# A chunked delta rule and eight experts on one core: the last tile without its state update, its output in another PSUM bank, weight conversions in other tiles

**Profile.** How to read it: one execution, slowest core, us unless ns; L and a number is a source line. 1 busy time by engine, 2 the same in 40 slices (tenths; PEclk the granted TensorE clock), 3 DMA queues, 4 the chain that set the end, 5 groups by cost and what they waited for, 6 DMA issues and landing times. The chain is left out here.

```text
span 460.3 us, 20119 instructions
## 1 busy us (share of the span) xinstructions
PE 360.7 (78%) x8139; PEld 289.0 (63%) x8139; DVE 285.1 (62%) x627; ACT 191.4 (42%) x445; POOL 242.0 (53%) x292
## 2 busy tenths in 40 slices
PE   0989899771867999999854612799999999999980
PEld 0556666541656787777643512589989989987760
DVE  2797779973334577777665889346576576564440
ACT  3486777411434787677634510222322322311110
POOL 1252236994599533555505302637787776775221
PEclk9999999965765899999755555699999999999996
DMA  5843436352626653887501410203433433334111
GB/s 205 260 143 118 154 124 166 120 175 70 130 63 206 186 153 103 236 251 227 175 3 55 143 82 10 78 11 61 62 53 63 55 60 53 46 44 50 22 14 13
DMA packets 39121, 48.85 MB, mean 106 GB/s; under 512 B 12790, under 2 KB 34886, under 8 KB 38808
## 3 DMA queue, kind: packets, MB, share of 16 engines
q1 hardware_dynamic: 29178, 29.80, 21.4%
q0 software_dynamic: 9888, 18.29, 18.7%
HBM read 30.05 MB, written 16.45 MB: 101 GB/s over the span
## 5 line engine op out<-in xcount | busy, mean ns | idle before, releaser
L1709 POOL DMA_INDIRECT out<-yo,give x39 | 68.0, 1743 | 48.3 <-DVE yo L1681 38.4
L1564 PE MATMUL ps<-xs,w_up 128*128 128x256 f16 (+1 forms) x552 | 78.0, 260 | 2.2 <-issue 2.2
L1621 ACT ACTIVATE xb<-xs 64x256 f16<-64x256 f16 (+1 forms) x23 | 8.8, 384 | 130.5 <-DVE xs L1644 130.5
L1564 PEld LDWEIGHTS ps<-xs,w_up 128*128 x552 | 53.1, 98 | 12.5 <-issue 3.4
L1688 POOL DMA_INDIRECT row<-d_x,take x39 | 39.1, 1003 | 35.4 <-DVE take L1435 23.8
L1681 DVE TENSOR_SCALAR yo<-ps,slot_gate 128x192 f32<-128x192 f32 x39 | 14.8, 414 | 49.7 <-PE ps L1584 49.7
L1673 DVE TENSOR_TENSOR hl<-hw,hh 128x512 f16<-128x512 f32 (+1 forms) x69 | 42.5, 616 | 2.4
L1584 PE MATMUL ps<-pjh,hh 128*128 x234 | 42.7, 250 | 0.4 <-DVE hl L1673 0.4
L1584 PE MATMUL ps<-pjh,hl 128*128 x234 | 42.4, 249 | 0.0
L1584 PE MATMUL ps<-pjl,hh 128*128 x234 | 42.4, 248 | 0.0
L1564 PE MATMUL ps<-xb,w_up 66*128 66x256 f16 (+1 forms) x138 | 36.0, 261 | 0.0
(11 more groups left out here) (249 smaller groups left out, 914.8 us busy)
## 6 DMA issues: line engine op xcount, KB each, us to landing
pjs<-wproj POOLq DMA_DIRECT2D x6, 576.0 KB, 7.7
d_kv<-kvw SPq DMA_DIRECT2D x8, 384.0 KB, 2.5
d_pt<-w_up SPq DMA_DIRECT2D x16, 192.0 KB, 2.5
kvt<-d_kv SPq DMA_DIRECT2D x16, 192.0 KB
pt<-d_pt SPq DMA_DIRECT2D x16, 192.0 KB, 2.7
x_sb<-wfc POOLq DMA_DIRECT2D x6, 384.0 KB, 4.9
fcs<-wfc POOLq DMA_DIRECT2D x6, 384.0 KB, 4.4
w_up<-wfc SPq DMA_DIRECT2D x4, 384.0 KB, 5.5
```

Source lines behind the costliest of these rows:

```text
L1564: last = nc.tensor.matmul(ps[:, NP * u + m // 2, (m % 2) * n:(m % 2 + 1) * n], w[k][:, m * 128:(m + 1) * 128], x, start=(k == 0), stop=(k ...
L1709: nc.gpsimd.indirect_dma_start(out, bass.IndirectOffsetOnAxis(ap=give[:, at:at + 1], axis=0), yo[s % YB][:, half, :], None, compute_op=ALU ...
```

**Timings so far.**

| | us |
|---|---|
| median of 3 runs | 466.21 |
| the runs | 466.21, 462.42, 466.90 |
| the profiled execution, its own time | 462.43 |
| its span, first to last instruction | 460.3 |
| mean granted clock of TensorE | 0.859 of 2.4 GHz |

**Task.**

```python
def step(S, inp):
    qi, ki, vi, bi = inp
    kk = jnp.einsum('bhid,bhjd->bhij', ki, ki)
    T = eye + jnp.where(strict, bi[..., :, None] * kk, 0.0)
    rhs = bi[..., None] * (vi - jnp.einsum('bhcd,bhde->bhce', ki, S))
    U = jax.scipy.linalg.solve_triangular(T, rhs, lower=True)
    qk = jnp.einsum('bhid,bhjd->bhij', qi, ki)
    O = jnp.einsum('bhcd,bhde->bhce', qi, S) + jnp.einsum('bhij,bhje->bhie', jnp.where(incl, qk, 0.0), U)
    S_new = S + jnp.einsum('bhcd,bhce->bhde', ki, U)
    return (S_new, O)
...
x = x + (t + o @ Wo)          # t: the normalised tokens
```

**Modification.** Five edits in one. PE leaves out `k_u` in tile 15. The turned output of tile 15 goes to bank 6, so that `turn_o(15)` waits for nothing in bank 7, while `project(15)`, whose y stays in bank 7, now waits for `y_out` of tile 14. `high_at` and `low_at` give the conversions to other tiles: ACT does `(0,)`, `(1, 2)`, `(3,)` in tiles 0 to 2, then `expert_high(c+1)`, and nothing in tile 15; DVE does nothing in tile 0, then `(0,)`, `(1,)`, `(2, 3)`, then `expert_low(c)`. Nothing is left behind tile 15. Expert 2 is loaded by SP in the first stage at b = 6, once all residuals are made, into `x_sb` and the end of `pjh`; POOL issues expert 3 in tile 3 and experts 4 to 7 in its tiles 6, 8, 10 and 12, before in 9, 11, 13 and 15. POOL no longer makes a `kx` for tile 15.

```diff
-        STAGED, KA = 2, 6
-        early_fc = [w_up[2 + e][:, 2:E, :].rearrange("p e n -> p (e n)").bitcast(f32) for e in range(STAGED)]
-        early_pj = [pjl[:, 2 * e + 1:2 * e + 3, :].rearrange("p e n -> p (e n)").bitcast(f32) for e in range(STAGED)]
+        STAGED, KA = 3, 6
+        early_fc = [w_up[2 + e][:, 2:E, :].rearrange("p e n -> p (e n)").bitcast(f32) for e in range(2)]
+        early_fc.append(x_sb[:, :, :].rearrange("p t c -> p (t c)")[:, 0:3 * HID])
+        early_pj = [half[:, first:first + 2, :].rearrange("p e n -> p (e n)").bitcast(f32)
+                    for half, first in ((pjl, 1), (pjl, 3), (pjh, E - 2))]
...
-                    for e in range(STAGED):
+                    for e in range(2):
                         load_expert(sp, e, early_fc[e], early_pj[e], staged[e])
...
                     for b in range(B):
+                        if b + 2 == B:
+                            sp.wait_ge(t_added, ONE + B)
+                            load_expert(sp, 2, early_fc[2], early_pj[2], staged[2])
...
+            def o_bank(c):
+
+                return 6 if isinstance(c, int) and c == NC - 1 else 7
...
-                if e >= 2 + STAGED:
+                if e >= 4:
                     eng.wait_ge(fs_hi, 4 * (e - 1))
                     eng.wait_ge(fs_lo, 3 * (e - 1))
...
-                        if c >= KA:
+                        if KA <= c < NC - 1:
...
-                        elif c in (3, 5):
-                            expert_in(pool, (c + 1) // 2)
-                        elif c % 2 == 1 and c >= 9:
-                            expert_in(pool, (c - 1) // 2)
+                        elif c == 3:
+                            expert_in(pool, 3)
+                        elif c % 2 == 0 and 6 <= c <= 12:
+                            expert_in(pool, c // 2 + 1)
...
+                    def low_at(c):
+
+                        return {0: (), 1: (0,), 2: (1,), 3: (2, 3)}.get(c, (c,))
...
-                        if c >= 2:
-                            expert_low(c - 2)
+                        for i in low_at(c):
+                            expert_low(i)
                         if c:
                             y_in(c - 1)
                     o_low(NC - 1)
-                    expert_low(NC - 2)
-                    expert_low(NC - 1)
                     y_in(NC - 1)
...
+                    def high_at(c):
+
+                        return {0: (0,), 1: (1, 2), 2: (3,), NC - 1: ()}.get(c, (c + 1,))
...
-                                act.wait_ge(fs_ld[e % 2], 80 * (e // 2))
+                                act.wait_ge(fs_ld[e % 2], 80 * ((e - 2 + e % 2) // 2))
...
-                            if e == STAGED:
-                                act.wait_ge(fs_lo, 3 * STAGED)
+                            if e == 2:
+                                act.wait_ge(fs_lo, 3)
...
-                        if not first(c):
+                        if not first(c) and o_bank(c) == 7:
                             pe.wait_ge(y_out, c)
                         for hf in range(2):
-                            last = nc.tensor.transpose(ps[0:HC, 7, hf * TP:(hf + 1) * TP],
+                            last = nc.tensor.transpose(ps[0:HC, o_bank(c), hf * TP:(hf + 1) * TP],
...
+                        if o_bank(c) != 7:
+                            pe.wait_ge(y_out, c)
...
-                        k_u(c, u, n)
+                        if more:
+                            k_u(c, u, n)
                         output(c, u, n)
```

More of the change, by code:

```diff
@@ L918, in o_low @@
                             dve.wait_ge(y_done, c - 1)
-                        nc.vector.tensor_tensor(oTl[c % 2][:, :, :].rearrange("p a n -> p (a n)"), ps[0:HC, 7, 0:2 * TP],
+                        nc.vector.tensor_tensor(oTl[c % 2][:, :, :].rearrange("p a n -> p (a n)"), ps[0:HC, o_bank(c), 0:2 * TP],
                                                 oTh[c % 2][:, :, :].rearrange("p a n -> p (a n)"), ALU.subtract)\
@@ L1034, in o_high @@
                             act.wait_ge(y_done, c - 1)
-                        nc.scalar.activation(oTh[c % 2][:, :, :].rearrange("p a n -> p (a n)"), ps[0:HC, 7, 0:2 * TP],
+                        nc.scalar.activation(oTh[c % 2][:, :, :].rearrange("p a n -> p (a n)"), ps[0:HC, o_bank(c), 0:2 * TP],
                                              ACT.Copy).then_inc(oh_done, 1)
@@ L1080, in _ @@
                         o_in(c)
-                        if c:
-                            expert_high(c - 1)
+                        for i in high_at(c):
+                            expert_high(i)
                         if c + 1 < NC:
@@ L1085, in _ @@
                     o_high(NC - 1)
-                    expert_high(NC - 1)
                     act.wait_ge(mv2, 6)
```

**Effect.** Run time went down by 1.1%.

Over 4 runs the kernel after takes 458.5 us (457.34 to 459.92) where the kernel before takes 464.75 us in 4 runs: a ratio of 0.9894, interval 0.9863 to 0.9925. Run twice more, each time beside the kernel before, it took 0.9925 [0.9887, 0.9964] and 0.9889 [0.9852, 0.9927] of it. Its own median is steady (458.5, 458.88, 458.88); that of before was 462.77 (30 runs), 463.6 (16) and 464.41 (17). The ratios leave out single runs over 1.5% above the fastest of the same kernel; the medians keep them. So the change gives about one per cent, 3.5 to 5.2 us by these ratios. The profiled execution took 457.34 us, its span is 455.2.

What follows compares the result with a forecast made beforehand. The prediction took the unbroken chain of waits up to the routing's start at 243.80 us as the bound. Gains 1.33 + 0.75 + 2.3 = 4.4, less 0.5, made 3.9 us: 466.21 - 3.9 = 462.3 us, range 458.0 to 466.3.

Steps and rivals of the forecast that it cites:

- rival (a): Whole kernel: the gain is as forecast, but the runs after fall on the lower level, 458.5 us; chance 0.31.
- Low halves behind the output: End of tile 15 on DVE: without expert_low(14) and expert_low(15) ahead, project(15)'s result is added 2.3 us sooner.
- Bank 6: Tile 15's transposes turn_o(15): in bank 6 they need not wait for DVE's read of tile 14's y, 0.75 us gained.
- The update: State update k_u(15), 24 matmuls ahead of output(15): without it the output begins 1.33 us earlier.
- Tile 3: DVE in tile 3 holds expert_low(2) and (3) together, which delays k_u(4): cost 0.5 us, between 0 and 0.98.
- Loads: Experts' loads moved earlier on POOL, with kx and the k and v loads behind them: cost taken as 0.
- Rival (b): Tiles 9, 11, 13, 15: k and v loads come late behind POOL's kx; 5.6 us lost, 467.9 us; chance 0.13.
- The store behind expert 2: First stage, SP's queue: store waits for expert 2, DVE late by 1.7 or 5.3 us, cover 3.55; cost taken 0.
- Rival (c): End of recurrence: ACT's last conversion slips and expert_low(15) holds y_in(14); 2.3 us of gain lost, 464.6 us; chance 0.06.

**Why the prediction was right, and where it was not.**

The time, 458.5, lies in the range (458.0 to 466.3) but not at the forecast, 462.3; it is the number of rival (a), which had 0.31, and by its ratio the change stands at the border of one per cent, just on the side of faster, which had 0.37. But (a)'s reason, that the runs after would fall on a lower level, is not borne out: the 63 later runs of before lie anywhere from 458.4 to 468.0, with no two levels.

**The step that failed is the carry to the median.** The profiled execution minus 3.9 us gave 458.5 us; I then added the 3.8 us by which the median of three runs lay above it. Over 63 later runs the medians of before are 462.8 to 464.4; 466.21 was a high draw of three. The sum itself, 3.9, was right in size, but partly by luck: a term of 1.33 us that was not there was made up for by gains that no term had.

**Low halves behind the output: 2.3 forecast, 2.28 measured** (conversions alone).

**Bank 6: 0.75 forecast.** The wait of 0.54 us comes back with bank 7, and with it 0.7 to 0.9 us of the last stretch. In time alone it can't be told from nothing.

**The update: 1.33 forecast, 0 measured (5.72 us with it, 5.70 without).** This term was mis-sized. Its cost was read from a stretch at the granted clock of 0.50; at 1.00 the 24 matmuls hold the output up from 231.31 to 232.03 in the kernel with the update back, 0.72 us. And nothing was asked about what is late next: the instructions. The stop of 0.60 us in `w_state(15)` in the earlier trace rows was the sign of it; the prediction calls it a fetch stall, puts it beside the loads of the weights, and keeps it for the range alone. Once tile 15 runs faster than its instructions come, a shorter program gains only what lies behind the last stop: 34 matmuls with the update, 9 without it. With the stops moved away, ACT's and DVE's queues take their place.

**Not forecast: tile 14, 1.3 to 1.9 us, and the clock in tile 15.** The clock stays at 1.00 up to 232 to 235 us in the kernel after; before it falls between 224 and 226, with the conversions alone between 226 and 228. With only the update or only the bank back it does not fall before 232. Which of the edits does it, and by what, no run here shows. In tile 15 the low halves and the bank make 3.0 to 3.2 of the 3.9 to 4.9 us; the rest goes with this clock (the matmuls of project(14) take 0.25 us for 0.37, the transposes behind them 0.42 for 0.63), but no run separates it.

**Tile 3: 0.5 forecast.** The wait is there (0.85 us), but uo(0) to uo(14) is 99.76 to 101.82 us after and 100.03 to 101.24 before: the scatter of the stops in the first tiles is larger than the term.

**Loads: 0 forecast, 0 seen.** Rival (b) is out: in tiles 7 to 15 no matmul waits for a load or for POOL's `kx`. Landing of loads issued from 183 to 200 us, kernel after, answers the last of the earlier trace rows:

```profile
kvt<-d_kv SPq DMA_DIRECT2D x2, 192.0 KB, 3.7
```

The 3.7 us (3.6 taken) is the landing of the second of the two, issued at 193.78. The one at risk, issued at 191.08 behind `kx(9)`, has none in the trace, but `w_and_u(11)` began at 197.03 with no wait for it, so it landed in under 6.0 us. The rule of the Trainium skill ("DMA: Bandwidth & Descriptors", "Queues, rings and completion order") that queues take turns agrees with this, but these rows do not decide it: the expert's last transfer, issued at 188.40, landed at 194.8, so a load that had waited for it could have come in time too. The store behind expert 2, timelines of SP and DVE, answers the earlier trace rows:

```profile
96.69 0.38 SPq L339 DMA_DIRECT2D d_n<-w_up  x1
...
105.07 0.56 DVE L589 TENSOR_TENSOR w_up<-ps,cst 128x384 f32<-128x384 f32 x1 [4.33 <-PE ps L702]
109.25 0.36 DVE L600 TENSOR_TENSOR w_up<-w_up,beta 128x192 f32<-128x192 f32 x1
...
110.61 0.39 SPq L339 DMA_DIRECT2D d_n<-w_up  x1
```

Behind the expert on SP's own queue the store at 96.69 took 6.5 us to land, where the one at 93.53 took 3.2 before; the expert's last transfer landed at 102.9, the store at 103.2. That agrees with the other half of the rule, one queue in ring order. But the batch did not wait for it: it came 105.07 - 101.52 = 3.55 us later than before (1.7 taken, 5.3 the bound), and its wait is TensorE's, whose products for it began 1.55 us later and stopped for 1.60 us with no releaser. It ended at 109.61, SP took it up at 110.61: of 3.55 us of cover 1.0 was left, and the cost was 0 as forecast, by less than thought. Rival (c) did not come, but half of its mechanism is the next limit: with the stops gone TensorE waits 0.52 us for ACT's work behind that last conversion, and 1.50 us for DVE's low half, with `expert_low(15)` ahead of `y_in(14)`.

**What to carry to other kernels.**

Before an instruction is taken off the end of a chain, ask what is late next there, instructions included: a "stop without releaser" in code that runs for the first time can be a limit and not noise, and removing work ahead of it gained nothing here. Look for such stops at equal distances in the instruction count. Take the drop from the profiled execution and apply it to a base of many runs; a median of three was off by 1.8 to 3.4 us here, a third of the gain or more.

**What the runs showed of the hardware.**

The stops are instruction fetch: they lie 256 instructions apart, they move with the count and not with the operations, and packets on a queue for instructions come ahead of them. The table of DMA queues of the kernel after, that queue; packets, MB, share over the whole execution:

```profile
q8 instruction: 38, 0.62, 0.6%
```

and the same from 220 to 234 us:

```profile
q8 instruction: 3, 0.05, 1.3%
```

0.62 MB in 38 packets are 16.3 kB each. TensorE's program has some 10,000 instructions by the count above, 39 times 256; with 206 more of them there are 39 packets. From 160 to 220 us, while the loop repeats, this queue moves nothing, and TensorE has no such stop (a second instruction queue, 17 packets and 0.14 MB in all, moves four there); at the end its three packets come at 221.5, 225.0 and 229.0 us (to half a us), and TensorE's stops end at 227.92 and 231.30, 1.8 to 2.9 us behind the last two. The two stops of tile 15 ended 3.4 to 4.2 us apart, with the update or without it, and 3.9 at the half clock (230.09 and 234.02 with update out and bank 6). The 256 instructions between them took TensorE of the kernel after 2.5 us (227.92 to 230.42), so it stood. In the kernel before they took it from 228.89 to some 233.4 (62 of the output's 96 matmuls, which run from 232.48 for 1.48 us), 4.5 us at the clock of 0.50 and with the update among them, so it did not: the stop that ate the update's gain was hidden by the slow clock and by the update itself. The kernel with the conversions alone, slow and with the update, has no stop there either.

The Trainium skill, "Runtime: NRT & Kernel Launch", section "Instruction fetch mechanics", gives the same block, 16 KiB or 256 instructions, and calls its cost mostly hidden. Block and trace agree; hidden it is not here, where stops of 0.20 to 2.71 us stand in matmuls that run for the first time (written out, or in a loop's first pass) in the profiles of the kernel after.

An instruction with two waits for a semaphore that is already set cost TensorE 0.11 us, in rows of 157 and 206.
